# Three attention stages of a multi-stage transformer kernel: the first unit's last pieces of preparation move behind its first scores

**Profile.** How to read it: one execution, slowest core, us unless ns; L and a number is a source line. 1 busy time by engine, 2 the same in 40 slices (tenths; PEclk the granted TensorE clock), 3 DMA queues, 4 the chain that set the end, 5 groups by cost and what they waited for, 6 DMA issues and landing times. The chain is left out here.

```text
span 3702.4 us, 65028 instructions
## 1 busy us (share of the span) xinstructions
PE 3272.8 (88%) x22056; PEld 2164.9 (58%) x22058; DVE 2623.3 (71%) x8715; ACT 1941.2 (52%) x5283; POOL 990.5 (27%) x960
## 2 busy tenths in 40 slices
PE   6999999987898699998899999987799659999984
PEld 4666767654455344444667667665455337878862
DVE  5888888775444787882788888876544477777767
ACT  4667767655222266775577767665322115555541
POOL 3212112233444100112221212133444432222213
PEclk8999999998999598998999999998899769999996
DMA  4140400012755422212060400011565500000001
GB/s 128 54 166 10 163 1 1 20 48 73 199 88 85 106 58 58 53 43 72 1 213 7 166 7 1 1 35 48 165 127 97 146 3 15 1 15 4 1 25 34
DMA packets 200543, 235.03 MB, mean 63 GB/s; under 512 B 18710, under 2 KB 186840, under 8 KB 199384
## 3 DMA queue, kind: packets, MB, share of 16 engines
q1 hardware_dynamic: 169272, 190.73, 16.9%
q0 software_dynamic: 30944, 40.14, 6.3%
HBM read 98.38 MB, written 133.73 MB: 63 GB/s over the span
## 5 line engine op out<-in xcount | busy, mean ns | idle before, releaser
L1841 ACT ACTIVATE p_prob<-bank,p_small 128x256 f32<-128x256 f32 (+3 forms) x1280 | 647.2, 515 | 160.5 <-DVE p_small L2017 151.9
L2017 DVE CUSTOM_DVE_ANT_0 bank<-bank,p_mask 128x256 f32<-128x256 f32 (+3 forms) x1280 | 580.5, 492 | 146.4 <-PE bank L1572 89.2
L2374 POOL TENSOR_TENSOR p_tm<-p_rope_a,p_rope_b 128x512 f32<-128x512 f32 x192 | 246.2, 1282 | 1274.6 <-DVE p_rope_b L1997 1271.1
L1846 ACT ACTIVATE p_prT<-bank 128x512 f32<-128x512 f32 x752 | 427.1, 601 | 235.7 <-PE bank L1581 195.9
L1572 PE MATMUL bank<-p_k,p_q 64*128 64x256 f32 (+3 forms) x3840 | 529.3, 348 | 21.6 <-ACT p_prob L1841 19.7
L1581 PE MATMUL bank<-g_ident,p_prob 128*128 128x128 f32 x3008 | 446.8, 287 | 70.1 <-DVE p_prob L2026 36.0
L1581 PEld LDWEIGHTS bank<-g_ident,p_prob 128*128 128x128 f32 x3008 | 335.7, 143 | 169.2 <-issue 68.6
L1590 PE MATMUL bank<-p_prT,p_v 128*64 128x512 f32 (+1 forms) x1504 | 428.8, 616 | 1.7 <-issue 1.3
L2026 DVE TENSOR_SCALAR p_prob<-p_prob,p_small 128x256 f32<-128x256 f32 (+3 forms) x1280 | 412.8, 386 | 11.3
L1572 PEld LDWEIGHTS bank<-p_k,p_q 64*128 64x128 f32 (+1 forms) x3840 | 339.3, 189 | 125.8 <-issue 67.8
L2063 DVE TENSOR_REDUCE p_nmax<-bank 128x1 f32<-128x512 f32 x512 | 321.0, 685 | 59.8 <-PE bank L1631 57.6
(11 more groups left out here) (296 smaller groups left out, 6152.7 us busy)
## 6 DMA issues: line engine op xcount, KB each, us to landing
sorted<-p_blank SPq DMA_DIRECT2D x32, 2304.0 KB, 19.1
p_w<-in_L_ffn_w SPq DMA_DIRECT2D x96, 256.0 KB, 4.5
p_h_in<-sorted SPq DMA_DIRECT2D x158, 144.0 KB
p_k_st<-k_saved SPq DMA_DIRECT2D x16, 288.0 KB
p_q_st<-q_saved SPq DMA_DIRECT2D x16, 288.0 KB
g_stage<-in_L_ffn_wq SPq DMA_DIRECT2D x8, 512.0 KB, 3.8
g_stage<-in_L_ffn_wo SPq DMA_DIRECT2D x16, 256.0 KB, 4.4
q_saved<-p_qp SPq DMA_DIRECT2D x16, 256.0 KB, 3.4
```

What stands on the lines that cost most here:

```text
L1841: act.activation(s.prob.ap[:, 0:s.o.w], s.use.ap[:, 0:s.o.w], ACT.Exp, bias=sm[:, 0, j:j + 1], scale=-1.0, accum_out=sm[:, 1, j:j + 1]).th ...
L1846: act.activation(s.prT.ap, s.use.ap, ACT.Copy).then_inc(s.use.free[0].sem)
L2017: dve.tensor_tensor_reduce(x, x, A.mask[:, A.mask.shape[1] - o.w:], -1.0, FAR, ALU.add, ALU.min, o.sm.ap[:, 0, h.j:h.j + 1]).then_inc(made)
```

**Timings so far.**

| | before |
|---|---|
| median of 3 runs | 3708.04 us (3699.18 to 3708.91) |
| the profiled execution | 3704.2 us, span 3702.4 us |
| TensorE (PE) busy | 3272.8 us, 88% |
| VectorE (DVE) busy | 2623.3 us, 71% |
| ScalarE (ACT) busy | 1941.2 us, 52% |
| GpSimd (POOL) busy | 990.5 us, 27% |
| mean granted TensorE clock | 0.937 |

**Task.**

```python
# inside _L0_ffn_ref, 32 query heads of 64, 8 key heads
h = _rms(x, ln_w)
q = (h @ wq).reshape(B, S, NHEADS, HEAD_DIM)
k = (h @ wk).reshape(B, S, KVHEADS, HEAD_DIM)
v = (h @ wv).reshape(B, S, KVHEADS, HEAD_DIM)
q, k = _rope(q, k)
k = jnp.repeat(k, g, axis=2)
v = jnp.repeat(v, g, axis=2)
scores = jnp.einsum('bqhd,bkhd->bhqk', q, k) / np.float32(np.sqrt(HEAD_DIM))
scores = jnp.where(causal[None, None], scores, jnp.float32(-1e+30))
attn = jax.nn.softmax(scores, -1)
o = jnp.einsum('bhqk,bkhd->bqhd', attn, v).reshape(B, S, NHEADS * HEAD_DIM)
x = x + o @ wo
...
# _L1_attn_ref: the same with 16 heads of 128, 4 key heads, and a window
# of 128 keys back in place of the causal mask
...
x = x + 0.5 * _L0_ffn_ref(_layernorm(x), ...)
x = x + _L0_attn_ref(_layernorm(x), ...)
x = x + 0.5 * _L0_ffn_ref(_layernorm(x), ...)
x = x + 0.5 * _L1_ffn_ref(_layernorm(x), ...)
x = x + _L1_attn_ref(_layernorm(x), ...)
x = x + 0.5 * _L1_ffn_ref(_layernorm(x), ...)
```

**Patch.** Unit 0's `prepare` is consumed up to piece 20 of 32 ahead of the groups: the products of tiles 0, 1 and 2, and the turns of tiles 0 and 1. The last 12 pieces (products of tile 3, turns of tiles 2 and 3) are chained in front of unit 1's, and for the first 12 calls of `beside()` of unit 0 one piece more is taken than otherwise: 2 in place of 1 at head size 64, 3 in place of 2 at head size 128. The two feature turns of batch 1 are let in at pieces 12 and 16, not 16 and 20. From the 13th call on, the pieces come where they did.

```diff
--- before.py
+++ after.py
@@ -559,8 +559,9 @@
         routing, done = [], []
         units = [(c, b) for c in range(NU) for b in range(B)]
         made = Phase()
-        for n_piece, _ in enumerate(prepare(0, 0, made)):
-            if n_piece in (6, 8, 16, 20):
+        first, behind = prepare(0, 0, made), 3 * T
+        for n_piece, _ in enumerate(itertools.islice(first, 8 * T - behind)):
+            if n_piece in (6, 8, 12, 16):
                 next(normed[1])
         prev = settled = full = None
         pend = []
@@ -576,11 +577,17 @@
                 split_qkv(c + 1, slot_qkv)
                 split_o(c + 1, slot_o)
             back = prepare(*nxt, made) if nxt else iter(())
+            if n_u == 0:
+                back, early = itertools.chain(first, back), behind
+            else:
+                early = 0
             steps = [(t, g) for t in range(T) for g in range(nk)]
             pieces = 8 * T // (KV * len(steps))
 
+            slots = iter([pieces + 1] * early)
+
             def beside():
-                for _ in range(pieces):
+                for _ in range(next(slots, pieces)):
                     next(back, None)
                 route_on()
```

**Outcome.** About level: a run takes 0.26% less time than it did.

| | before | after |
|---|---|---|
| median | 3704.32 us (22 runs) | 3695.97 us (22 runs) |
| lowest to highest | 3695.96 to 3713.18 | 3685.22 to 3703.77 |
| ratio after : before | | 0.9974, 95% interval 0.9966 to 0.9982 |
| the profiled execution | 3704.2 us, span 3702.4 | 3694.9 us, span 3693.1 |
| TensorE busy | 3272.8 us | 3268.2 us |

The account below looks back on a forecast made before the run. The prediction took TensorE as the busiest engine in the attention stages once groups run, but waiting in their openings. Terms of 3, 3 and 4 us less 1 gave 9 us off 3708: 3699 us, range 3684 to 3711.

Parts of the forecast that it names:

- The sum: 9 us of 3708: Whole kernel: 10 us of covered waits in the three attention stages, less 1, saves 9 us of 3708.
- 1 us given back: First group steps: deducted from the gain because VectorE is already busy 8.84 and 8.45 of 10 us there.
- the last stage's term: Last attention stage: 4 us won as the wait for the last tile's sum, 3.42 us in the profile, goes.
- The wait for the last tile's sum, covered by the first scores: Stage openings: TensorE's wait for GpSimd's sum goes, about 3 us in the first stage, 3 middle, 4 last.
- The 4.2 us in front of the feature turn stay: First stage's opening: TensorE's 4.22 us wait remains, as the turn is asked for earlier but its inputs come no sooner.
- The clock, which the prediction named as what might carry the gain past 0.3%: Gain above 0.3% (11 us) if the clock recovers sooner or gaps in the first steps fill as well: chance 0.36.
- Slower by crowding VectorE, the way to the other side: First group steps: doubled pieces crowd VectorE, softmaxes come later, clock sags longer, about 3720 us; slower by over 0.3%: 0.10.
- the room that the prediction saw on TensorE: First group steps: TensorE is busy only 5.99 and 6.04 of 10 us, so it can take moved work.

**Why the prediction was right in its sum and wrong in its terms.**

The main cause of the measured gain of 0.26% (8 to 10 us of 3704) is that twelve pieces of the first unit's preparation go behind its first scores in the first two attention stages. Over the same work, from the first product of the stage to one late instruction, the first stage takes 572.4 and 572.0 us in two traces of the changed kernel where three programs that have it unchanged take 575.5, 576.6 and 576.5. The middle stage takes 552.9 and 552.5 us where they take 557.0, 557.7 and 557.9. That is 4.0 and 4.9 us, 8.9 together; the last stage adds nothing that the traces can tell from the clock's variation. Most of it, 3.1 and 3.2 us by two traces of each, lies in the openings, the first 72 to 75 and 99 to 103 us of the two stages. Behind them 0.8 us of the first stage come from one of two traces of before, the other being as short as the change, and 1.5 us of the middle stage come as well when only the feature turns are moved.

A kernel that keeps the moved pieces, but lets the feature turns of batch 1 in elsewhere, has the whole gain (0.9976, interval 0.9965 to 0.9987) and the short stages, 572.4 and 552.7 us. One with the change in the last stage alone has no gain that can be seen (0.9994, 0.9980 to 1.0009). The totals by themselves don't tell the pieces from the feature turns: with the feature turns alone moved the kernel measured 0.9983 (0.9970 to 0.9995). That the pieces are the cause rests on the lengths of the stages, one or two traces of each kernel: with the turns alone they are 575.5 and 555.7 us.

**The sum: 9 us of 3708, measured 8 to 10.** Predicted were 3699 us; 3695.97 were measured. The 9 us were taken from 3708, the median of three runs; over 22 runs the kernel before takes 3704.32. The predicted terms were 3, 3 and 4 us for the three stages less 1 us given back. Measured are 4.0, 4.9 and about 0.3 (511.2 us, the mean of three traces with the last stage changed, against 511.5 without). The sum came out since the last stage's term was too large by 3.7 us, the other two were too small by 2.9 together, and the 1 us given back was not needed. That these misses cancel is luck.

**The wait for the last tile's sum, covered by the first scores.** This step had only half of the mechanism. With only the last turn moved behind the first scores, TensorE still waited 1.30 us of 1.83 for GpSimd's sum in the first stage and 3.07 us of 3.42 in the last. The scores of one step take 0.6 us, and the waiting turn is next in line. In the changed kernel the wait is 0.53 us in the first stage and gone in the last. Two steps of scores stand there between the products of tile 3 and the turn that waits for their sum. The rest of the wait goes because the sum comes sooner: from the end of these products to the start of the turn pass 2.45 us where it was 3.90, and 2.74 where it was 3.97. That part hangs on the feature turns, for which the prediction had no term: with them alone moved it is 2.79 and 2.74 us. Before, a feature turn stood in the middle of tile 3's products, and VectorE took the low parts of the turned batch ahead of tile 3's rotation. After, it begins the rotation as soon as TensorE's product is there. VectorE, first stage, before and after:

```profile
...
45.95 0.75 DVE L1959 SCALAR_TENSOR_TENSOR p_aT_lo<-bank,p_lnw,p_aT_hi 128x512 fp32r<-128x512 f32 x1 [3.01 <-ACT p_aT_hi L1818]
46.62 0.68 DVE L1994 TENSOR_TENSOR p_rope_a<-bank,p_cos 128x512 f32<-128x512 f32 x1
...
```

```profile
...
49.49 0.69 DVE L2001 TENSOR_TENSOR p_rope_a<-bank,p_cos 128x512 f32<-128x512 f32 x1 [1.65 <-PE bank L1554]
...
```

By themselves the earlier feature turns win nothing in the openings, for TensorE then stands idle for the sum (2.13 us in the first stage) with no scores to do, and waits 2.22 us in front of the feature turn in the last. In these rows each engine works its list in the order in which it was queued; the Trainium skill says the same in "PSUM — Partial Sum Buffer", section "Engine vs sequencer instructions": the queues of the other three compute engines are strict FIFO and matmuls start in program order. By that rule an instruction covers a wait only when it stands ahead of the one that waits, and the traces agree: with one step of scores ahead of the turn 1.30 us of 1.83 were left.

What is won in idle time is less than the two waits: 2.4 us in each of the first two stages (22.2 to 19.8 and 22.5 to 20.1, means of the traces with and without). The first scores have a new wait of 1.47 us for the keys of tile 1, which tile 3's products hid before. Up to the turn of tile 3 TensorE's waits in the first stage add up to 7.8 us before and 7.0 after. Another 1.0 us is won behind the first scores, where the softmax now starts sooner: the waits at the first turns of probabilities and the scores between them are 3.02 and 0.96 us before, 0.77 and 2.20 after.

**The last stage: predicted 4 us, measured 0.3.** This is the term that was mis-sized. The row gave 3.42 us for the wait, and the prediction shows no row for the rest of its 4. The wait went, and in its place TensorE waits 2.21 us for the normalised batch in front of the earlier feature turn (0.31 before), 1.45 us for the keys at the first scores, 1.83 us for another tile's sum and 2.33 us in front of a turn of keys. Idle time in the opening is 10.0 and 9.9 us, 9.3 and 10.5 in two traces of before. The earlier feature turn isn't what eats the gain: with it moved into the groups the idle time is 10.1 us. What stands in its place are waits behind VectorE, and the 2.33 us show their kind. The turn of keys waits for VectorE, and VectorE runs instruction behind instruction, with no gap, through softmax work, the rotation of the next unit's tile and then the part that is waited for:

```profile
...
3069.21 1.14 DVE L2033 TENSOR_SCALAR p_prob<-p_prob,p_small 128x256 f32<-128x256 f32 x4
3070.26 0.68 DVE L2001 TENSOR_TENSOR p_rope_a<-bank,p_cos 128x512 f32<-128x512 f32 x1
3070.86 0.41 DVE L2003 TENSOR_TENSOR p_rope_b<-bank,p_sin 128x256 f32<-128x256 f32 x1
3071.19 0.42 DVE L2004 TENSOR_TENSOR p_rope_b<-bank,p_sin 128x256 f32<-128x256 f32 x1
3071.52 0.28 DVE L2001 TENSOR_TENSOR p_rope_a<-bank,p_cos 128x128 f32<-128x128 f32 x1
3071.72 0.22 DVE L2003 TENSOR_TENSOR p_rope_b<-bank,p_sin 128x64 f32<-128x64 f32 x1
3071.85 0.22 DVE L2004 TENSOR_TENSOR p_rope_b<-bank,p_sin 128x64 f32<-128x64 f32 x1
3071.98 0.68 DVE L2038 TENSOR_TENSOR p_oT_lo<-bank,p_oT_hi 128x512 fp32r<-128x512 f32 x1
...
```

That this queue comes from the pieces taken three at a time there, not two, was not tried by itself; it is argued from these rows.

**The 4.2 us in front of the feature turn stay.** Right: 4.22 us before, 4.29 after. The reason is the normalisation of batch 1 on VectorE, GpSimd and ScalarE and not the turn: with the turn moved into the groups, TensorE waits 4.21 us in front of the next turn of keys.

**The clock, which the prediction named as what might carry the gain past 0.3%.** It had no term in the sum. Of the 4.0 and 4.9 us of the first two stages, 2.4 each are idle time, and the rest, 1.6 and 2.5 us, is the same instructions taking less time. Only a part of this can be laid to the change. In the opening of the first stage the granted clock is 0.88 in both traces after and 0.86 in both before. With 1.2 GHz, half of full speed, as the lower of its two levels, an estimate from these figures is (1 - 0.86) x 75.48 / 0.5 = 21 us at the lower level before and 17 us after, and TensorE's busy time falls from 61.91 and 61.03 to 60.69 and 60.40 us. In the opening of the middle stage nothing can be told: 0.90 and 0.88 before and 0.89 after, busy 83.83 and 85.73 us before and 84.17 after. The Trainium skill has the two levels and says that the gate goes by how busy TensorE has lately been ("TensorE: Matmul & The Clock Gate", section "What's actually happening"). The traces fit that for the first stage: behind the wait of 4.22 us before, and of 4.29 after, a product of 256 columns takes 0.41 us, and ahead of it 0.28. Idle time and clock don't split the gain in one fixed way, though: the kernel with the feature turns in the groups has 21.2 and 21.0 us of idle time, only 1.0 and 1.5 less than before, and takes 572.4 and 552.7 us all the same.

**Slower by crowding VectorE, the way to the other side.** It didn't come in the first two stages. In the same 10 us of time, if not over the same work, VectorE is busy 8.66 and 8.74 us, where it was 8.84 and 8.45, and TensorE went from 5.99 and 6.04 to 7.80 and 8.39 us. That agrees with the room that the prediction saw on TensorE. In the last stage the new waits behind VectorE fit such a crowding, and they cost the gain but no more than that.

**What stays open.** Moving only the feature turns measured 0.9983 (0.9970 to 0.9995), with the three stages together as long as before (1644.0 us against 1643.9 to 1645.9). The kernel before with blank lines measured 1.0003, so it isn't the reference that is high. In the one trace of the kernel with the turns alone, what lies outside the three stretches took 2047.1 us, against 2050.5 to 2058.5 in three traces with the first two stages unchanged. These stretches vary by some 10 us from run to run, and no run here places the 6 us. In both traces of the change they took 2057.2 and 2056.4 us, so its gain there is in the stages. But every kernel whose first two stages were reordered measured 0.9974 to 0.9983, and that a part of this comes with any new order, and not with the moved pieces, is not ruled out by the totals.

**What to carry to other kernels.**

Work put ahead of a waiting instruction covers its wait only by its own length: before moving a wait "behind" something, add up what will stand between the producer and the one that waits, here one or two steps of scores of 0.6 us. Then look at what keeps the awaited result late: a feature turn in the middle of a tile's products put other work ahead of the tile's rotation on VectorE, and cost over 1 us. When an engine is 85% busy in the steps that receive moved work, as VectorE was here, count a wait that disappears as won only after listing the new waits of the same stretch. For gains of a few microseconds in a long program, measure the same work between two fixed instructions in both traces; here that told 4 and 5 us apart from stretches that wander by 10.

**What the runs showed of the hardware beyond what was expected.**

Two traces of one program gave the last opening 60.38 and 62.31 us, with idle times 10.0 and 9.9 us: the granted clock, 0.92 and 0.88, makes the difference. The long stretch of experts and small attention between the first two attention stages took 1136.8 to 1146.7 us in three traces of programs that don't differ up to its end, so a single look at the total can't judge a change of this size.
